# A decoder layer with soft experts: the final normalization of the last chunk moves from VectorE to GpSimd

### What is the reference?

```python
def _layernorm(x, axis=-1, eps=1e-05):
    m = jnp.mean(x, axis=axis, keepdims=True)
    v = jnp.var(x, axis=axis, keepdims=True)
    return (x - m) / jnp.sqrt(v + eps)
...
    def _L0_ffn_ref(x, phi, W, b):
        ...
        B, M, D = (4, 512, 256)
        N, P = (64, 32)
        logits = jnp.einsum('bmd,dnp->bmnp', x, phi)
        dispatch = jax.nn.softmax(logits, axis=0)
        bsz, m, n, p = logits.shape
        combine = jax.nn.softmax(logits.reshape(bsz, m, n * p), axis=-1).reshape(bsz, m, n, p)
        slots = jnp.einsum('bmd,bmnp->bnpd', x, dispatch)
        y = jnp.einsum('bnpd,nde->bnpe', slots, W) + b[None, :, None, :]
        out = jnp.einsum('bnpd,bmnp->bmd', y, combine)
        return out
    x = _layernorm(x + _L0_attn_ref(x, L0_attn_Wq, L0_attn_Wk, L0_attn_Wv, L0_attn_Wo), axis=-1)
    x = _layernorm(x + _L0_xattn_ref(x, ctx_1024, ctx_1024, mask_Bx16xSxS2_ff0, ...), axis=-1)
    x = _layernorm(x + _L0_ffn_ref(x, L0_ffn_phi, L0_ffn_W, L0_ffn_b), axis=-1)
    return x
```

### Which lines change?

`normalise` moves from VectorE's program to GpSimd's. It takes the same two column scalars (the negated mean and the reciprocal root of each tile) and all four tiles of a quad are done together, right behind the root of the following quad in GpSimd's list; GpSimd also waits for ScalarE's squares of the quad. VectorE's two half calls are gone.

```diff
--- before.py
+++ after.py
@@ -1385,14 +1385,6 @@
                 dve.wait_ge(sig["f_squares"], Q4 * (k + 1))
                 nc.vector.tensor_scalar(n_veps[:, k], n_squares[:, k], 1.0 / D, LN_EPS, ALU.mult, ALU.add).then_inc(sig["f_veps"], 1)
 
-            def normalise(k, half):
-
-                dve.wait_ge(sig["f_rstd"], k + 1)
-                for j in (2 * half, 2 * half + 1):
-                    b = Q4 * k + j
-                    nc.vector.tensor_scalar(acc[:, b, 0:D], acc[:, b, 0:D], n_negmean[:, k, j:j + 1], n_rstd[:, k, j:j + 1],
-                                            ALU.add, ALU.mult).then_inc(sig["f_normed"], 1)
-
             phi_lo(0)
             for t in range(T_LAST):
                 l, e, s, y, turned, o = (quad_at(t, lag) for lag in (1, E_LAG + 1, S_LAG, Y_LAG, C_LAG + 1, O_LAG))
@@ -1406,7 +1398,7 @@
                     nc.vector.tensor_tensor(f_cT[:, turned % 2, LO].rearrange("p q m -> p (q m)"), b_cT[:, :],
                                             f_cT[:, turned % 2, HI].rearrange("p q m -> p (q m)"), ALU.subtract).then_inc(sig["f_cT_lo"], 1)
                 between(t, l, e)
-                added, squared, normed = (final_at(t, at) for at in (ADD_AT, VAR_AT, NORM_AT))
+                added, squared = (final_at(t, at) for at in (ADD_AT, VAR_AT))
                 if added is not None:
                     row_scales(added)
                     add_rows(added, 0)
@@ -1424,14 +1416,10 @@
                 if o is not None:
                     for j in range(Q4):
                         accumulate(o, j)
-                if normed is not None:
-                    normalise(normed, 0)
                 if y is not None:
                     y_lo(y, 1)
                 if s is not None:
                     slots_lo(s, 1)
-                if normed is not None:
-                    normalise(normed, 1)
 
         @block.gpsimd
         def _(pool):
@@ -1497,6 +1485,15 @@
 
             def over_quad(ap):
                 return ap.unsqueeze(1).broadcast_to([P, Q4, P])
+
+            def normalise(k):
+
+                pool.wait_ge(sig["f_rstd"], k + 1)
+                pool.wait_ge(sig["f_squares"], Q4 * (k + 1))
+                for j in range(Q4):
+                    b = Q4 * k + j
+                    pool.tensor_scalar(acc[:, b, 0:D], acc[:, b, 0:D], n_negmean[:, k, j:j + 1], n_rstd[:, k, j:j + 1],
+                                       ALU.add, ALU.mult).then_inc(sig["f_normed"], 1)
 
             for t in range(T_LAST):
                 d, e = quad_at(t, D_LAG), quad_at(t, E_LAG)
@@ -1533,6 +1530,9 @@
                 if k is not None:
                     pool.wait_ge(sig["f_veps"], k + 1)
                     pool.tensor_tensor(n_rstd[:, k], n_veps[:, k], n_half[:, 0:Q4], ALU.pow).then_inc(sig["f_rstd"], 1)
+                k = final_at(t, NORM_AT)
+                if k is not None:
+                    normalise(k)
 
 
 # ---- launch: one core; the host only lays the inputs out
```

### Where does the old version spend its time?

The page is one execution under the profiler, slowest core; times in us unless marked ns, Lnnn a source line. Parts: engine busy times, 40 slices in busy tenths (PEclk is TensorE's granted clock), DMA queues, the critical chain, the costliest instruction groups (busy, mean ns, idle before and its releaser), DMA issues.

```text
span 4254.3 us, 151824 instructions
## 1 busy us (share of the span) xinstructions
PE 3803.0 (89%) x50434; PEld 3093.0 (73%) x50434; DVE 3413.8 (80%) x10793; ACT 3471.5 (82%) x11373; POOL 2208.2 (52%) x1882
## 2 busy tenths in 40 slices
PE   4888888888888888888559999999999999999986
PEld 3566666666666666665348988888988888898875
DVE  4777777777777777778658888888888888888888
ACT  4888888888888888989638888888888888888876
POOL 1344444444444444444556666666666666666632
PEclk8999999999999999999789999999999999999998
DMA  1222222222222222222154444444444444444434
GB/s 52 74 67 68 76 67 70 74 67 72 71 67 77 69 68 76 67 68 74 55 174 152 147 144 150 148 142 148 150 144 148 150 144 147 149 145 146 126 102 157
DMA packets 544665, 455.97 MB, mean 107 GB/s; under 512 B 45696, under 2 KB 535936, under 8 KB 544256
## 3 DMA queue, kind: packets, MB, share of 16 engines
q1 hardware_dynamic: 544256, 450.28, 34.5%
HBM read 391.38 MB, written 33.55 MB: 100 GB/s over the span
## 4 chain that ended last, share of the span: by engine, by line
PE 57%; ACT 18%; issue 10%; DVE 9%; POOL 2%; ACTq 2%; DVEq 1%; DMA 1%; SPq 1%; POOLq 0%
PE bank_score_b L695 15%; ACT arena L797 8%; PE bank_score_a L708 7%; PE bank_turn L722 7%; PE bank_score_s L747 7%; ACT arena L806 4%; PE bank_value L594 3%; PE bank_score_b L690 3%; PE bank_turn L505 2%; PE bank_score_s L538 2%; PE bank_turn L734 2%; PE bank_turn L514 2%; PE bank_score_a L555 2%; ACT arena L815 2%; ACT arena L785 1%
## 5 line engine op out<-in xcount | busy, mean ns | idle before, releaser
L695 PE MATMUL bank_score_b<-arena 128*128 128x256 f16 x6144 | 822.3, 274 | 0.0
L797 ACT ACTIVATE arena<-arena 128x128 f32<-128x128 f32 x2048 | 798.8, 409 | 1.8 <-DVE arena L1067 1.5
L1459 POOL TENSOR_TENSOR arena<-arena 128x512 f32<-128x512 f32 x256 | 266.4, 1041 | 803.9 <-DVE arena L1101 803.6
L695 PEld LDWEIGHTS bank_score_b<-arena 128*128 128x128 f16 x6144 | 601.8, 98 | 76.1 <-DVE arena L1356 6.9
L1043 DVE TENSOR_TENSOR arena<-bank_turn,arena 128x256 f16<-128x256 f32 (+3 forms) x704 | 331.7, 493 | 220.4 <-ACT arena L785 220.0
L929 ACT ACTIVATE arena<-bank_score_b 128x512 f16<-128x512 f32 x512 | 300.9, 588 | 248.7 <-PE bank_score_b L695 244.8
L785 ACT ACTIVATE arena<-bank_turn 128x256 f16<-128x256 f32 (+3 forms) x704 | 303.8, 444 | 220.2 <-PE bank_turn L505 122.6
L1525 POOL TENSOR_TENSOR arena<-arena 128x512 f32<-128x512 f32 x192 | 244.7, 1274 | 420.8 <-ACT arena L965 420.8
L1339 DVE TENSOR_TENSOR arena<-bank_score_b,arena 128x512 f16<-128x512 f32 x512 | 352.4, 688 | 136.3 <-ACT arena L929 132.6
L708 PE MATMUL bank_score_a<-arena 128*128 128x128 f16 x6144 | 430.0, 220 | 4.6 <-POOL arena L1528 3.2
L1528 POOL TENSOR_TENSOR arena<-arena 128x512 f16<-128x512 f32 x256 | 299.1, 1168 | 252.1 <-ACT arena L970 252.1
(11 more groups left out here) (140 smaller groups left out, 11589.3 us busy)
## 6 DMA issues: line engine op xcount, KB each, us to landing
arena<-scratch_x2T SPq DMA_DIRECT2D x256, 512.0 KB, 4.7
arena<-scratch_x_parts SPq DMA_DIRECT2D x256, 512.0 KB, 3.9
arena<-in_mask_dram SPq DMA_DIRECT2D x256, 256.0 KB, 2.9
arena<-arena SPq DMA_DIRECT2D x1536, 16.0 KB, 1.8
arena<-in_x_dram SPq DMA_DIRECT2D x128, 128.0 KB, 2.8
arena<-in_w_ffn_dram SPq DMA_DIRECT2D x64, 256.0 KB, 4.2
arena<-in_ctx_dram SPq DMA_DIRECT2D x64, 128.0 KB, 2.6
scratch_x<-arena SPq DMA_DIRECT2D x64, 128.0 KB, 1.8
```

The lines of the kernel that those rows point to most:

```text
L695: last = mm(dst, f_slT[:, y % 2, a, k, x_].rearrange("p b s -> p (b s)"), f_w[:, slot, p, k, x_, :], start=False, stop=k == DT - 1 and i == 2)
L797: last = nc.scalar.activation(c_prob[:, r, :], c_prob[:, r, :], ACT.Exp, bias=c_negmax[:, r:r + 1], scale=-1.0, accum_out=one(c_sum[:, st. ...
```

### How fast was the old version?

| what | us |
|---|---|
| time, median of 3 runs | 4249.01 (4247.5 to 4249.63) |
| the profiled execution's own time | 4256.21 |
| its span | 4254.3 |
| PE busy | 3803.0 (89%) |
| DVE busy | 3413.8 (80%) |
| ACT busy | 3471.5 (82%) |
| POOL busy | 2208.2 (52%) |

### What did the forecast say?

VectorE was taken to set the pace of the last 16 steps, with normalization on the chain that ends last; 4249 - 19 (steps) + 5 (end) = 4235 us, range 4223 to 4252 us.

### What happened to the run time?

About level: a run takes 0.38% less time than it did.

| | us |
|---|---|
| before, median of 6 runs | 4248.49 (4246.17 to 4249.63) |
| after, median of 6 runs | 4231.6 (4228.51 to 4236.85) |
| ratio after to before | 0.9962, 95% interval 0.9949 to 0.9975 |

A forecast was written before the change was run, and what follows sets the result against it.

The forecast's parts named there:

- the term for the steps: Last 16 steps: 1.6 us for each of ten full steps and about 1 us for three thinner ones, 19 us gained.
- The first 1.24 us of a step fall off the chain, and part of the other 0.72 us: Four operations leave VectorE each step: 1.24 us ahead of subtraction L1339 falls off the chain; part of 0.72 us may follow.
- a bonus on top of VectorE's load: TensorE's first product after idling takes 1.28 us for six matmuls, others 0.66 us; less idle time may return some.
- ScalarE or TensorE would become the limit: In the last steps, with VectorE relieved and TensorE idling less, ScalarE or TensorE becomes the limit; no separate size given.
- GpSimd has room, and a tile takes it about 0.6 us.: GpSimd idles about 7 us a step before L1528; 0.6 us a tile, 2.4 us a quad, hides in full steps.
- GpSimd's subtraction was indeed delayed: In the full steps GpSimd's normalization delays its subtraction L1508; no size given.
- The rival at 1.3 us a tile: GpSimd takes 5.2 us a quad, VectorE is held up, tail grows 13 us: about 4262 us; slower 0.17.
- It may hold up VectorE's residual additions.: GpSimd's normalization may hold up VectorE's residual additions, which read two tiles of the same memory; no size given.
- The end gives back about 5 us.: Around the last root, three quads on GpSimd at 2.4 us each replace VectorE's at about 0.4 us a tile.

### Why was the prediction right in its time, and where its reasons fell short?

The change took the time from 4248.49 to 4231.6 us (ratio 0.9962, 0.9949 to 0.9975); 4235 us was forecast, as 19 us gained in the steps and 5 us given back at the end. In the traces, from GpSimd's first root (the reciprocal root of one quad's variances; there are sixteen, one a step) to the end, 21.0 us were gained and 3.4 us given back: 17.6 us and not 14. Both misses lie on the same side. That the term for the steps came so near is in part luck, for the gain has another make-up than the one forecast.

**The main cause.** VectorE was the limit of the last chunk's steps, and the place of the normalization in its list hurt in two further ways. The nine full steps (from the second root to the eleventh) took 92.55 us before and 75.43 us after, and these 17.1 us have three parts, told apart by runs and counted in this order:

- 8.1 us are TensorE's clock. Two tiles of normalization stood ahead of the subtraction (L1339) that TensorE waits for, it waited 2.6 us in each full step, and in two steps of three its next products ran at 1.2 GHz (1.28 us for six matmuls that otherwise take 0.66 us); such steps took 10.6 to 10.9 us and the others 9.37 us. With 24 extra matmuls put into the wait in each step, so that 1.4 us of it were left, and nothing else changed, the clock stayed at 1.00, all nine steps took 9.38 us on average, 84.41 us together, and the kernel 4240.35 us. VectorE was then busy 83.78 of the 84.41 us. The same matmuls in the changed kernel moved nothing (75.46 us).
- 5.2 us more come with the place alone. With all four tiles left on VectorE, but behind that subtraction and the next, the nine steps took 79.22 us. What changed is that VectorE's operation no longer ran beside GpSimd's subtraction: one tile took 408 ns on average instead of 488, and none over 414 ns instead of 1002. Nine times the 0.59 us by which the first of the four operations was held up make 5.3 us. That this overlap is the reason is read from the two timelines and this sum; no run moved GpSimd's subtraction alone.
- 3.8 us, from 79.22 to 75.43, are the work that left VectorE. This part is seen in the traces alone: the kernel with the later place took 4233.05 us, ratio 0.9957 (0.9944 to 0.9969), which can't be told from the change's 0.9962.

So most of the gain didn't need GpSimd at all: the later place on VectorE alone gave 13.9 of the 17.6 us in the traces, from the first root to the end.

**"The first 1.24 us of a step fall off the chain, and part of the other 0.72 us": 1.6 us a full step, 1 us a thin one.** The sizes were nearly right: 17.1 us in nine full steps is 1.9 us each (16 us were forecast for ten; the step ahead of these nine gave nothing), and the four thinner steps gave 3.9 us where 3 us were forecast for three. The weights in it were wrong. The clock was named as a bonus on top of VectorE's load; it is the largest of the three parts. And the 1.24 us were taken for the plain length of two operations, when 0.6 us of them were VectorE held up by GpSimd. That ScalarE or TensorE would become the limit held: the changed kernel's chain goes in turn through TensorE, ScalarE's squares and VectorE, which is busy 70.30 of 75.43 us, and with the normalization left out of the kernel altogether VectorE was busy 2.2 us less and the nine steps only 0.65 us shorter.

**"GpSimd has room, and a tile takes it about 0.6 us."** A tile took 0.54 us, and those 0.65 us are all that the nine steps paid for it, so it is hidden. This step held. GpSimd's subtraction was indeed delayed, to 3.1 us behind the start of the root instead of 1.0 us, and the profile shows nobody waiting for it. The rival at 1.3 us a tile was far off.

**"It may hold up VectorE's residual additions."** It did: their mean went from 496 to 654 ns, 10.3 us in all. In the steady steps one runs beside GpSimd's subtraction and one beside its low part of the dispatch weights:

```profile
4160.14 0.71 DVE L1375 SCALAR_TENSOR_TENSOR arena<-arena 128x256 f32<-128x256 f32 x1
...
4162.79 1.38 DVE L1375 SCALAR_TENSOR_TENSOR arena<-arena 128x256 f32<-128x256 f32 x1
```

A free one takes 0.48 us. Of these 10.3 us, 7.3 us were no new cost: the small mean operation behind them had run into the same GpSimd operation before (11.8 us for sixteen, 4.5 us after). So VectorE's three groups together fell by 25.3 us and not by the 28.3 us of the normalization. The Trainium skill, "SBUF — State Buffer", section "Who interferes with whom", says that VectorE operations with two SBUF inputs, and those in a two-port mode, use a port pair shared with GpSimd, that this pair is locked exclusively, and that whoever comes second is blocked; it counts `tensor_scalar`, the normalization's operation, among those that can enter such a mode. The trace agrees that both operations are held up: the addition with two SBUF inputs took 1.38 instead of 0.48 us and the normalization 1.00 instead of 0.41 us, and each ended 0.15 to 0.3 us behind the GpSimd operation that had started first. That the normalization ran in a two-port mode is not shown by the trace. The same section says that a VectorE operation with at most one SBUF input, outside these modes, does not contend with GpSimd. The trace agrees: the accumulation, whose second input is in PSUM, keeps its 0.47 us beside GpSimd's normalization.

**"The end gives back about 5 us."** It gave back 3.4 us (8.4 us before, 11.8 us after, from the last root but one to the end). The term was too large by 1.6 us, and the words behind it don't give it: three quads at 2.4 us in place of three at 1.6 us make 2.4 us, not 5. About 5 us (7.2 - 1.4 - 1.0 = 4.8) comes out only if most of VectorE's work counts as hidden, as the trace of the kernel before shows it. Its last two quads in one row:

```profile
4247.98 2.83 DVE L1393 TENSOR_SCALAR arena<-arena 128x256 f32<-128x256 f32 x8
```

The first of them ran beside the last root, which started at 4248.15 us, and only the second, 1.4 us, stood behind it; and GpSimd sat idle for 1.0 us ahead of this root. After the change both quads stand behind the last root, 4.32 us, and one ahead of it, 2.17 us. What is left of the miss is mostly the size of a tile, 0.54 and not 0.6 us, some 0.7 us over twelve tiles, and the last two roots, which took 1.01 us and not 1.24 us each. With the last three quads alone put back on VectorE the stretch was 8.4 us again, and the kernel took 4226.85 us, ratio 0.9945 (0.9932 to 0.9959).

### What carries over to other kernels?

Before moving work to another engine, try it later in the same list: what counted first here is that it doesn't stand ahead of the operation for which TensorE waits, and 13.9 of the 17.6 us came without any move. A wait of TensorE costs twice if its clock falls with it, so compare the same matmuls' duration in steps of different length; extra matmuls in the wait, in both kernels, tell the share of the clock. Work that hides in an engine's idle time in the steady state stands bare at the end, so the last rounds belong on the engine that does it fastest.

### What did the runs show of the hardware?

- With one wait of 2.6 to 2.75 us in each step of TensorE, the granted clock was 0.89 over nine full steps: down in six of them, up in three. With waits of 1.7 to 1.9 us in steps of 8.4 us it was 1.00. With waits of up to 1.9 us in steps of 8.8 us it fell in one step of nine, 0.98 over all of them.
- GpSimd's operations on one tile with two column scalars started 0.54 us apart for 256 columns, and its operation on two tiles took 1.27 us for 512 columns, 0.64 us for 256. The Trainium skill, "GPSIMD Engine Reference", section "4.1 Engine selection", puts two-input operations at about half VectorE's speed and one-input ones at roughly line rate. For two inputs the traces agree: VectorE took 0.68 us for its operation of the same kind and size, SBUF to SBUF (L1306). For one input they don't: four tiles one behind another took 2.17 us on GpSimd and 1.38 us on VectorE, and per column the one-input operation gains only 15% over the two-input one; the measurement decides.
- In the tail, where the additions ran beside GpSimd's normalization, both were held up: two of the additions took 0.65 and 0.60 instead of 0.48 us, and the four tiles on GpSimd 2.98 instead of 2.17 us.
